# Channel sums of two layer-norm stages moved from TensorE's matmuls to GpSimd adds

**Trace summary.** One profiled execution on the slowest core, in us unless ns is written; L12 is line 12 of the kernel. 1 busy time (PEld: TensorE's weight loads), 2 busy tenths in 40 slices (PEclk: granted clock), 3 DMA queues, 4 the chain that ended last, 5 costly groups with the idle time before them and its releaser, 6 DMA issues. The chain is left out here.

```text
span 5419.0 us, 50330 instructions
## 1 busy us (share of the span) xinstructions
PE 4647.8 (86%) x14278; PEld 2524.3 (47%) x14279; DVE 3446.0 (64%) x5154; ACT 2160.5 (40%) x3560; POOL 2270.2 (42%) x2070
## 2 busy tenths in 40 slices
PE   7887888988778888699899899478699899997797
PEld 3332333433333333355455555355355455555576
DVE  4999999999999999669389365255232200103233
ACT  5665666665666666232232222212122211223232
POOL 4888988888889888401102200453000000001111
PEclk8999999999999999999999899689799999999898
DMA  4344334433444343200100000100111100001222
GB/s 148 119 129 148 127 120 140 135 109 119 143 131 133 128 139 106 70 31 0 57 31 15 32 4 16 49 13 18 40 50 56 52 0 2 0 0 46 65 72 97
DMA packets 222886, 391.80 MB, mean 72 GB/s; under 512 B 36146, under 2 KB 205912, under 8 KB 218300
## 3 DMA queue, kind: packets, MB, share of 16 engines
q1 hardware_dynamic: 214524, 383.83, 22.2%
q0 software_dynamic: 8128, 5.27, 0.6%
HBM read 337.13 MB, written 58.23 MB: 73 GB/s over the span
## 5 line engine op out<-in xcount | busy, mean ns | idle before, releaser
L907 POOL TENSOR_TENSOR DBU<-DU,BB 128x461 f32<-128x461 f32 (+1 forms) x1280 | 1372.2, 1087 | 298.6 <-DVE PS L951 286.8
L597 PE MATMUL PS<-G,ident 128*128 128x461 f32 (+1 forms) x2560 | 1151.3, 576 | 373.1 <-DVE G L962 370.5
L951 DVE TENSOR_TENSOR_SCAN PS<-PS,HC,DBU 128x461 f32<-128x461 f32 (+1 forms) x1024 | 1149.1, 1167 | 4.8 <-ACT PS L769 4.8
L769 ACT ACTIVATE PS<-DT,alog 128x461 f32<-128x461 f32 (+1 forms) x1280 | 825.2, 645 | 719.8 <-DVE PS L951 718.9
L597 PEld LDWEIGHTS PS<-G,ident 128*128 128x128 f32 x2560 | 457.7, 192 | 1029.8 <-DVE G L962 802.8
L962 DVE TENSOR_TENSOR G<-PS,CB 128x461 f32<-128x461 f32 (+1 forms) x1280 | 785.9, 624 | 8.3 <-PE PS L597 8.3
L3024 DVE TENSOR_TENSOR X<-X,PS 128x768 f32 x12 | 11.4, 954 | 554.8 <-PE PS L2991 554.8
L2980 PE MATMUL PS<-QT,N 128*128 x864 | 311.9, 488 | 4.7 <-ACTq L2997 4.7
L2991 PE MATMUL PS<-AT,XT 128*128 128x384 f32 x864 | 310.4, 486 | 0.0
L951 DVE TENSOR_TENSOR_SCAN PS<-PS,DBU 128x461 f32<-128x461 f32 (+1 forms) x256 | 271.7, 1106 | 58.8 <-POOL DBU L907 56.7
L1340 POOL TENSOR_TENSOR X<-X,FF x12 | 41.6, 3464 | 637.6 <-ACT EV L1335 637.6
(11 more groups left out here) (427 smaller groups left out, 7242.6 us busy)
## 6 DMA issues: line engine op xcount, KB each, us to landing
BB<-proj_dram SPq DMA_DIRECT2D x256, 461.0 KB, 4.0
CB<-proj_dram SPq DMA_DIRECT2D x64, 922.0 KB, 6.0
BB<-proj_dram SPq DMA_DIRECT2D x64, 460.0 KB, 4.5
ew<-in_l_w SPq DMA_DIRECT2D x16, 1024.0 KB, 6.7
CB<-proj_dram SPq DMA_DIRECT2D x16, 920.0 KB, 6.1
w_fc<-in_l_w_fc SPq DMA_DIRECT2D x4, 2048.0 KB, 11.7
XI<-xi_dram SPq DMA_DIRECT2D x8, 928.0 KB, 5.0
xi_dram<-XI SPq DMA_DIRECT2D x8, 922.0 KB, 6.7
```

The source lines that it names most:

```text
L597: pe.matmul(PS[:, j, :wide(g)], k.ident[:], G[:, S % 4, :wide(g)], start=False, stop=(n == DS - 1))\
L769: act.activation(DA(S), DT[:, j, :wide(g)], ACT.Exp, scale=w.alog[:, chunk(g)[1], j, n:n + 1]).then_inc(da_done, 1)
L907: pool.tensor_tensor(DBU[:, S % 4, :wide(g)], DU[:, j, :wide(g)], BB[:, 2 * u + n % 2, :wide(g)], ALU.mult).then_inc(dbu_done, 1)
L951: dve.tensor_tensor_scan(flow(HS(S), g), flow(DA(S), g), flow(DBU[:, S % 4, :wide(g)], g), start, ALU.mult, ALU.add).then_inc(h_done, 1)
```

**Old kernel.**

- time, median of 3: 5420.76 us (5400.2 to 5422.68)
- the profiled execution: 5420.76 us, span 5419.0 us
- mean granted clock of TensorE: 0.955
- TensorE busy: 4647.8 us (86%)
- VectorE busy: 3446.0 us (64%)
- ScalarE busy: 2160.5 us (40%)
- GpSimd busy: 2270.2 us (42%)

**Reference program.**

```python
def _L0_conv_ref(x, ...):
    seq = x.reshape(B, C, L).transpose(0, 2, 1)
    pos = jnp.concatenate([jnp.sin(sinu), jnp.cos(sinu)], axis=-1) * pos_scale
    h = _layernorm(seq, ln_g, ln_b) + pos
    ...                                        # two selective scans, then the residual
def _ln_t(v, eps=1e-5):
    m = jnp.mean(v, axis=-1, keepdims=True)
    s = jnp.var(v, axis=-1, keepdims=True)
    return (v - m) / jnp.sqrt(s + eps)
def _L3_ffn_ref(h, gate_w, gate_b, w1, b1, w2, b2):
    x = h.reshape(T, D)
    probs = jax.nn.softmax(x @ gate_w + gate_b, axis=-1)
    idx = jnp.argmax(probs, axis=-1)
    prb = jnp.take_along_axis(probs, idx[:, None], axis=1)[:, 0]
    one_hot = jax.nn.one_hot(idx, E, dtype=jnp.float32)
    pos = (jnp.cumsum(one_hot, axis=0) * one_hot).sum(-1).astype(jnp.int32) - 1
    kept = pos < C
    buf = jnp.zeros((E, C, D)).at[idx, jnp.where(kept, pos, C)].set(x, mode='drop')
    ...                                        # each expert's two layers on buf, gathered back
t = t + _L3_ffn_ref(_ln_t(t), ...)
```

**Modification.** In both stages GpSimd adds the two channel halves of each tile of X (into a new buffer xs), and later the two halves of the squares (in place), and TensorE does one matmul on each sum in place of two. TensorE now waits for x_summed and sq_summed; GpSimd waits for x's load, for mean_ready (a ring of 3) and for squared. In the first stage ScalarE scales the positions in two activations over all 2304 tokens at its step 3, not in two for each of six tiles at steps 2 to 7, and the adds wait for the positions once. In the routing stage the batches become 3, 3, 3, 2, 1 tiles, not 2, 3, 3, 3, 1, and GpSimd issues its scatters from step 9 on between the adds, three (one tile) in each of steps 9 to 13, and the others after its loop.

```diff
 def mamba_input
+                    if s < NV:
+                        if s % PART == 0:
+                            pool.wait_ge(x_in[s // PART], 16)
+                        if s >= DEEP:
+                            pool.wait_ge(mean_ready, s - DEEP + 1)
+                        pool.tensor_tensor(xs[:, s % DEEP, :], tile(s)[:, 0, :], tile(s)[:, 1, :], ALU.add)\
+                            .then_inc(x_summed, 1)
+                    if 2 <= s <= NV + 1:
+                        v = s - 2
+                        pool.wait_ge(squared, v + 1)
+                        pool.tensor_tensor(sq[:, v % DEEP, 0, :], sq[:, v % DEEP, 0, :], sq[:, v % DEEP, 1, :], ALU.add)\
+                            .then_inc(sq_summed, 1)
                     if s >= 4:
                         v = s - 4
                         pool.wait_ge(scaled, v + 1)
-                        pool.wait_ge(pos_done, KC * min(v + 1, NT))
+                        if v == 0:
+                            pool.wait_ge(pos_done, KC)
...
-                        for c in range(KC):
-                            mm = pe.matmul(k.PS[:, s % DEEP, :T], k.mean_w[:], tile(s)[:, c, :], start=(c == 0),
-                                           stop=(c == KC - 1))
-                        mm.then_inc(mean_ready, 1)
+                        pe.matmul(k.PS[:, s % DEEP, :T], k.mean_w[:], xs[:, s % DEEP, :], start=True, stop=True)\
+                          .then_inc(mean_ready, 1)
...
-                        for c in range(KC):
-                            mm = pe.matmul(k.PS[:, DEEP + v % DEEP, :T], k.mean_w[:], sq[:, v % DEEP, c, :], start=(c == 0),
-                                           stop=(c == KC - 1))
-                        mm.then_inc(var_ready, 1)
+                        pe.matmul(k.PS[:, DEEP + v % DEEP, :T], k.mean_w[:], sq[:, v % DEEP, 0, :], start=True, stop=True)\
+                          .then_inc(var_ready, 1)
...
-                    if 2 <= s < 2 + NT:
-                        if s == 2:
-                            act.wait_ge(pos_in, 48)
+                    if s == 3:
+                        act.wait_ge(pos_in, 48)
                         for c in range(KC):
-                            at = pos[:, c, (s - 2) * T:(s - 1) * T]
-                            act.activation(at, at, ACT.Identity, bias=gb[:, c, 1:2], scale=pscale[:]).then_inc(pos_done, 1)
+                            act.activation(pos[:, c, :], pos[:, c, :], ACT.Identity, bias=gb[:, c, 1:2], scale=pscale[:])\
+                               .then_inc(pos_done, 1)
...
 def route_images
-    BATCH = (2, 3, 3, 3, 1)
+    BATCH = (3, 3, 3, 2, 1)
...
+    SCATTER = BATCH[0] + 6
...
-                for t in range(TM):
+                for s in range(NV + 2):
+                    if s < NV:
+                        if s >= DEEP:
+                            pool.wait_ge(mean_ready, s - DEEP + 1)
+                        pool.tensor_tensor(xs[:, s % DEEP, :], k.X[:, 0, s * T:(s + 1) * T], k.X[:, 1, s * T:(s + 1) * T],
+                                           ALU.add).then_inc(x_summed, 1)
+                    if s >= 2:
+                        v = s - 2
+                        pool.wait_ge(squared, v + 1)
+                        pool.tensor_tensor(sq[:, v % DEEP, 0, :], sq[:, v % DEEP, 0, :], sq[:, v % DEEP, 1, :], ALU.add)\
+                            .then_inc(sq_summed, 1)
+                    if s >= SCATTER:
+                        for t in range(TT):
+                            scatter(TT * (s - SCATTER) + t)
+                for t in range(TT * (NV + 2 - SCATTER), TM):
                     scatter(t)
```

More of the change, by code:

```diff
@@ L144, in mamba_input @@
         pscale = sb("pscale", [P, 1])
+        xs = sb("xs", [P, DEEP, T])
         sq = sb("sq", [P, DEEP, KC, T])
@@ L147, in mamba_input @@
         used = sems(nc, ctx, "x_in0", "x_in1", "x_in2", "x_in3", "mean_in", "const_in", "pos_in", "params", "eps_set",
-                    "mean_ready", "centered", "squared", "var_ready", "logged", "inverted",
+                    "x_summed", "mean_ready", "centered", "squared", "sq_summed", "var_ready", "logged", "inverted",
                     "scaled", "pos_done", "a_exp", "padded", "pad_out")
         (x_in0, x_in1, x_in2, x_in3, mean_in, const_in, pos_in, params, eps_set,
-         mean_ready, centered, squared, var_ready, logged, inverted,
+         x_summed, mean_ready, centered, squared, sq_summed, var_ready, logged, inverted,
          scaled, pos_done, a_exp, padded, pad_out) = used
@@ L206, in _ @@
                     if s < NV:
-                        if s % PART == 0:
-                            pe.wait_ge(x_in[s // PART], 16)
+                        pe.wait_ge(x_summed, s + 1)
                         if s >= DEEP:
                             pe.wait_ge(centered, s - DEEP + 1)
-                        for c in range(KC):
-                            mm = pe.matmul(k.PS[:, s % DEEP, :T], k.mean_w[:], tile(s)[:, c, :], start=(c == 0),
-                                           stop=(c == KC - 1))
-                        mm.then_inc(mean_ready, 1)
+                        pe.matmul(k.PS[:, s % DEEP, :T], k.mean_w[:], xs[:, s % DEEP, :], start=True, stop=True)\
+                          .then_inc(mean_ready, 1)
                     if s >= 1:
                         v = s - 1
-                        pe.wait_ge(squared, v + 1)
+                        pe.wait_ge(sq_summed, v + 1)
                         if v >= DEEP:
                             pe.wait_ge(logged, v - DEEP + 1)
-                        for c in range(KC):
-                            mm = pe.matmul(k.PS[:, DEEP + v % DEEP, :T], k.mean_w[:], sq[:, v % DEEP, c, :], start=(c == 0),
-                                           stop=(c == KC - 1))
-                        mm.then_inc(var_ready, 1)
+                        pe.matmul(k.PS[:, DEEP + v % DEEP, :T], k.mean_w[:], sq[:, v % DEEP, 0, :], start=True, stop=True)\
+                          .then_inc(var_ready, 1)
             @block.scalar
@@ L279, in _ @@
                         v = s - 3
-                        dve.wait_ge(pos_done, KC * min(v + 1, NT))
+                        if v == 0:
+                            dve.wait_ge(pos_done, KC)
                         dve.wait_ge(scaled, v + 1)
@@ L3204, in route_images @@
         gate_b = sb("gate_b", [P, NE])
-        used = sems(nc, ctx, "mean_ready", "centered", "squared", "var_ready", "logged",
+        used = sems(nc, ctx, "x_summed", "mean_ready", "centered", "squared", "sq_summed", "var_ready", "logged",
                     "inverted", "normalized", "turn_set", "t_ready", "t_done", "tok_in", "gate_in", "lg_shifted", "lg_exp",
                     "oh_done", "count_ready", "slot_done")
-        (mean_ready, centered, squared, var_ready, logged,
+        (x_summed, mean_ready, centered, squared, sq_summed, var_ready, logged,
          inverted, normalized, turn_set, t_ready, t_done, tok_in, gate_in, lg_shifted, lg_exp,
@@ L3261, in _ @@
                     if s < NV:
+                        pe.wait_ge(x_summed, s + 1)
                         if s >= 2:
                             pe.wait_ge(centered, s - 1)
[L3264 to L3267, removed]
+                        pe.matmul(k.PS[:, s % 2, :T], k.mean_w[:], xs[:, s % DEEP, :], start=True, stop=True)\
+                          .then_inc(mean_ready, 1)
                     if 1 <= s <= NV:
                         v = s - 1
-                        pe.wait_ge(squared, v + 1)
+                        pe.wait_ge(sq_summed, v + 1)
                         if v >= 2:
                             pe.wait_ge(logged, v - 1)
[L3273 to L3276, removed]
+                        pe.matmul(k.PS[:, 2 + v % 2, :T], k.mean_w[:], sq[:, v % DEEP, 0, :], start=True, stop=True)\
+                          .then_inc(var_ready, 1)
                     if s >= 3:
```

**After the run.** The kernel now needs 0.58% more time.

| | before | after |
|---|---|---|
| median, first comparison (6 runs each) | 5408.3 us | 5444.18 us |
| ratio, 95% interval | | 1.0058 (1.0036 to 1.0081) |
| median, second comparison (13 and 6 runs, another job) | 5389.2 us | 5410.96 us |
| ratio, 95% interval | | 1.0047 (1.0029 to 1.0065) |
| the profiled execution, span | 5419.0 us | 5448.2 us |

The kernel became slower by about half a per cent. TensorE is busy 22.6 us less, and both changed stages are longer: the first by 15.2 us, the routing stage by 8.5 us. The routing stage is measured here from the end of VectorE's last add ahead of it (4925.55 + 0.95 before, 4944.34 + 0.95 after) to the end of the last scatter (5030.39 + 0.98 before, 5057.74 + 0.97 after).

The account below looks back on a forecast made before the run. Only the ends of the first and routing layer-norm stages, set by GpSimd's last position add and last row scatter, were taken to count: 5421 + 5 - 9 = 5417 us, within half a per cent, range 5400 to 5428.

Parts of the forecast that it names:

- The first stage, put at 5 us and up to 9: First layer-norm stage: GpSimd's last position add moves from 49.6 to near 55 us, so +5 us, up to +9.
- GpSimd's first position add: First stage: with positions landing at 18.3 us, this add can go at about 23.5 us.
- 28 queued adds: First stage: GpSimd still has 28 adds behind the first, at 1.1 us about 31 us, ending near 55.
- Their length was put right (5 us): First stage: the two wide position activations on ScalarE, put at 5 us as an estimate.
- TensorE's relief: Routing stage: half the mean and variance matmuls leave TensorE, taking its pace from about 5 to 4.2 us a tile.
- The routing stage, put at a gain of 9 us: Routing stage: the last row scatter ends near 5021 us and not 5030.4, so -9 us.
- GpSimd's backlog: Routing stage: scatters between the adds delay the last variances, but GpSimd's queued work covers that; no size given.
- the first scatter at 40 us: Routing stage: scatters begin one tile later but at about 4967 us on the trace, and should hardly stand idle.
- The other side: Both stages: adds stretch beside VectorE, first costs +12 us, routing gains nothing, 5433 us; slower by over 0.5% had chance 0.03.
- The range: Whole kernel: 5400 to 5428 us, set more by the earlier spread of 5400 to 5423 than by the sum.

**Why the prediction was wrong.**

**The main cause.** The kernel is about 0.5% slower (ratio 1.0047 and 1.0058 in two comparisons) because the adds that moved to GpSimd hold up the other engines in both layer norms. In the first stage they stretch VectorE's scalings, and the two wide position activations on ScalarE stall VectorE and GpSimd: the stage ends at 64.7 us in place of 49.6. In the routing stage a GpSimd that waits for slots keeps back the adds that the norm needs: the stage takes 110 to 114.5 us in place of 105. Together that is 20 to 25 us. With the first stage alone changed the kernel took 5416.3 us against 5408.2, with the routing stage alone 5420.3. The two ratios, 1.0021 and 1.0025, add up to 1.0046. That they meet 1.0047 so closely is in part luck: the medians are 8 and 12 us above before, where in those runs' profiles the stages are 15 and 5 us longer, and the intervals are wide (4 to 19 us and 6 to 21 us). The traces bear out that the first stage's loss is kept. In four profiles with that stage as in the changed kernel the graph layer's first mean matmul starts at 3400.0 to 3403.6 us, in two with the stage as before at 3385.9 and 3389.3, so 11 to 18 us are still there.

**The first stage, put at 5 us and up to 9.** The sign was right, the size was not: it costs 15.2 us. The prediction let GpSimd's first position add go at 23.5 us and counted 28 queued adds behind it at 1.1 us each, 31 us, as if the other engines only delivered. The first add went at 26.24 us, and the 28 adds lasted 38.5 us, 34.1 of them busy and the rest waits. Two terms were missing.

- VectorE and GpSimd stretch each other. Before, VectorE's pair of scalings took 1.13 us, its whole work on a tile 2.4 us, and the stage's pace was 3.0 us a tile while ScalarE also scaled positions and 2.5 behind that. So VectorE had no room for longer instructions. Beside GpSimd's new adds the pair took 2.71 us and the pace fell to 4.0 us a tile. With the inverse root read from PSUM, so that the scaling has one tile in SBUF to read and not two, the pair was at 1.13 us again, the pace 3.2 us, and the stage ended 5.3 us earlier. The Trainium skill has the rule (SBUF — State Buffer, Who interferes with whom): "A DVE instruction with two SBUF inputs contends with a GpSimd instruction that reads SBUF". The traces agree in both directions: the subtraction, with one operand in PSUM, stays at 0.94 us beside a GpSimd add, while the position add with two in SBUF went from 0.54 to 1.36 us.
- The two wide position activations hold ScalarE for 4.49 us in one piece. Their length was put right (5 us), but not their start: they began at 21.61 us, behind the third tile's inverse root, and not when the positions landed. And VectorE waits for them as well (5.32 us), and with it the chain of all later tiles. With the positions scaled tile by tile again the stage ended 5.6 us earlier.

The two repairs give 5.3 and 5.6 us one at a time; they were not tried together. Some 4 us are left, and no run shows their cause by itself. GpSimd's three adds are a part: free of stretching they follow each other at 0.96 us, so by an estimate from those rows they need 2.9 us a tile where the old stage needed 2.5 in its last part. The position add that is still stretched is another.

**TensorE's relief.** For the first stage the prediction gave it no value, and that is near enough: TensorE needed 2.6 us a tile there, but VectorE, the next to hold the stage, 2.4. In the routing stage, where half the mean and variance matmuls were to shorten TensorE's pace from about 5 to 4.2 us a tile, the relief is real but smaller: the steps between VectorE's subtractions fell from 5.4 us (4952.03 to 4957.39) to 4.7 us (4973.48 to 4978.20). TensorE is busy 22.6 us less over the kernel, and the changed kernel gains nothing from it.

**The routing stage, put at a gain of 9 us.** The prediction held that the scatters would hardly stand idle and that GpSimd's backlog would cover late variances. This is the step that failed in sign: the stage lost 5 to 10 us. Counted from the stage's start, it had the first scatter at 40 us, then 46 us of scatters and 8 us of adds. In the trace the first scatter came at 45.0 us, because the slots of a first batch of three tiles were not known before; six adds of 1.0 us lay among the scatters; and the stream stood idle 8.4, 5.3 and 2.9 us, 16.6 us where the prediction had next to nothing and the kernel before 15.2. The first of these gaps is made by the new order. GpSimd had reached the first scatter 9.2 us before its slots were known. It takes its instructions in order, so the adds of the next tiles stood behind that wait; TensorE then waited 7.9 us for such an add and VectorE 10.4 us for the mean. VectorE computes the next slots only after that, so the next scatter waited too (8.4 us). There was no backlog to cover anything: scatters and norm waited for each other in turn. With the mixing begun two steps later, when the slots are ready, the waits for slots inside the loop were gone, 4.0 us of idle time were left behind it, and the stage took 103.2 us: 10.2 less than in the changed kernel's profile (7 to 11 less than in the five with the earlier mixing) and 1.7 less than before. So the wait ahead of the adds made the loss, and neither the adds nor their number; the new order of batches was not tried by itself.

**The other side.** The prediction did name the outcome as its strongest alternative: adds stretched beside VectorE (+12 us), and a routing stage held by adds queued behind scatters that gains nothing, 5433 us. The mechanisms were the right ones, and both were undersized: the first stage cost 15.2 us, and the routing stage did not merely gain nothing but lost 5 to 10. The fault lay in the weight, a chance of 0.03 for slower by over 0.5%. Rows that bear on it were in the trace of before: VectorE's pair of scalings took 1.52 us in place of 1.13 where it met a GpSimd add, and VectorE's own work filled 2.4 us of the first stage's 2.5 us a tile.

**The range.** 5400 to 5428 us was built around a sum that was 24 to 29 us too low: -4 us worked out, 20 to 25 us found. The median of 5444 us lies 16 us above it. The first comparison's 36 us are more than the two stages give. Between the two profiled executions, which are 29.2 us apart, 6.1 us lie in the untouched graph layer; whether its spread makes the rest of the 36 was not measured run by run. The second comparison gave 22 us between medians, and its 5411 us fall into the range only because the kernel before ran 19 us faster in that job too.

**What to carry to other kernels.**

Before work is moved from TensorE to GpSimd, look at VectorE in that very stage. If its own work nearly fills the time of a tile with instructions whose operands both lie in SBUF, a part of GpSimd's adds comes on top of VectorE's time: here two new adds of 1.0 us took its tile from 2.5 to 4.0 us. Putting one operand of the scaling into PSUM took that instruction back from 2.71 to 1.13 us.

On an engine that serves two chains, never place an instruction that waits for a late result ahead of work that this result's own producers need. Mix the second chain in only from the step at which its inputs are ready, as read from the trace; here that was worth 7 to 11 us. A merged instruction may cost its whole length at the point where others wait for its engine: two wide activations took 4.49 us where the six pairs of before took 1.3 us each, 7.8 in all, and yet the stage was 5.6 us shorter with the pairs.

**What the runs showed of the hardware.**

The stretching is nearly whole waiting, not a slower rate. This shows best in the run in which the inverse root was read from PSUM. GpSimd's add of 384 floats a partition took 1.01 us there beside a pair of scalings that read PSUM (39.41 us), and 1.32 us where it met an instruction with two SBUF operands (41.32). On the other side VectorE's 0.54 us add took 1.36 us and ended 0.4 us after GpSimd's add beside it had ended (41.80 against 41.37). By the Trainium skill (SBUF — State Buffer, SBUF: two separate sides) the port pair that the two engines share is "an exclusive lock, not a bandwidth split"; these lines fit that.

TensorE's granted clock was lower with half the matmuls in the first stage. From 26 to 45 us it was full (2.4 GHz) before, where TensorE was busy 17.8 of the 19 us. In the four profiles with the stage as in the changed kernel it was 0.82 once and 0.50 (1.2 GHz) three times. The stage ended between 64.7 and 65.1 us in all four, so here the clock cost at most 0.4 us.
